# Seven quarter products in place of eight in the scores of a graph attention kernel

## The chip, the cores and the metric

The kernel runs on one core of one Trainium2 chip. The metric is the device time of one execution in microseconds; less is better. Beside it stands the span of a profiled execution, from its first to its last instruction. The engines are called PE (TensorE), DVE (VectorE), ACT (ScalarE), POOL (GpSimd) and SP (SyncE, which here only issues transfers).

## The reference

For 4096 rows of 512 columns, a graph attention layer and a mixture of experts, each added to its input:

```python
def gnn(query, key, value, adj):                      # query = layernorm(x)
    q, k, v = query @ Wq.T + bq, key @ Wk.T + bk, value @ Wv.T + bv
    s = (q @ k.T) / 4096 ** 0.5 * adj
    s = where(abs(s) < 1e-5, -1e9, s)
    return softmax(s) @ v @ Wm.T + bm

x = x + gnn(layernorm(x), key, value, adj)
y = layernorm(x)
gate = softmax(y @ Wg + bg); top 2 of 8 experts, their gates scaled to sum 1
x = x + sum over the two experts of gate * (y @ We[e].T + be[e])
```

All is in float32; the comparison needs float32 accuracy, so the kernel splits operands into float16 parts.

## The kernel before

A float32 operand is held as two float16 halves, high and low. A product of two such operands is three matmuls: high by high, high by low, low by high (`product`, three lines of matmuls for each 128 rows of the contraction). The weights Wq and Wk are folded into one matrix ahead, as are Wv and Wm, so that keys go into the scores as they come and only queries and values are projected.

*Setup and projection.* In 8 groups (`project(g)`) of 512 rows the kernel projects values into `v`, queries into `q_scratch` in DRAM, and splits 512 keys (one chunk) into `kT`. POOL computes `rstd` (an inverse square root) once a group.

*Attention.* The 4096 rows are 32 tiles of 128 (T = 32); the 4096 keys are 8 chunks of 512 (C = 8). PE's order is written out by hand in `attend(t)`: a score block of 12 matmuls (contraction 512 in four parts, three matmuls each) for each chunk of tile t, interleaved with a block of 12 matmuls of probabilities times values (`times_values`) for each chunk of tile t-1. Each score block goes to one of four PSUM banks. Then, for each chunk: DVE adds a constant of the row and multiplies with adjacency (`times_adj`, one operation), ACT takes the absolute value (`absolute`), DVE masks what is near zero and takes the maximum (`mask`, two operations). After the eighth chunk `softmax_bias` closes the tile. In the next tile ACT makes two exponentials for each chunk (`exponent`), DVE subtracts to make the low half (`low_half`), SP turns the probabilities with a transposing DMA (`turn_probs`), and PE multiplies them with the values.

*Routing.* Two tiles later the finished rows are normalized and routed: on DVE `residual`, `route_stats`, `route_rows`, `route_low`, `route_top2`, `route_gates`, `route_slots`; on POOL `inverse_deviation` (the `rstd` of the tile) and `scatter_rows`, which sends each row with an indirect DMA to a slot of its two experts, the second only after the first has landed; on PE `gate_logits` (8 small matmuls that need the turned row, `turn_rows` on SP) and `ranks` (2 small matmuls). `route_rows(t)` waits for the rstd of its tile and for the scatter of the tile before; `scatter_rows(t)` waits for `route_slots(t)`.

Every engine executes its list in the order written, and waits on counting semaphores. At the end the rows of each expert are gathered in blocks and multiplied with its weights. Tiles 2 to 17 also split the experts' weights beside (`piece_high`, `piece_low`).

In the kernel before, DVE closes a tile with these lines, and POOL's routing loop is this:

```python
                mask(t, 7)
                softmax_bias(t)
                if splits:
                    piece_low(t - 2, 3)
                if h is not None and not last:
                    route_slots(t - 2, h)
...
            with pool.Fori(0, TH) as t:
                inverse_deviation(t)
                scatter_rows(t, 0)
```

## Time and profile before

| | us |
|---|---|
| device time, median of 3 runs (lowest, highest) | 1799.52 (1799.22, 1800.54) |
| span of the profiled execution | 1802.0 |
| PE busy | 1767.0 |
| DVE busy | 1173.9 |
| ACT busy | 724.2 |
| POOL busy | 253.8 |

The profiled execution has no time of its own beside its span; the span is 2.5 us above the median of the runs. Busy times are sums over the whole span and engines work beside each other, so they don't add up to it. A matmul's row is longer than its slot, since matmuls are pipelined: the start-to-start distance of a run of them is what they cost.

### The profile page before, as it was taken

What the parts mean: (1) busy time and instruction counts of PE and PEld (TensorE: products, weight loads), DVE (VectorE), ACT (ScalarE), POOL (GpSimd) and SP (SyncE); (2) the same over time, 40 slices, a digit from 0 to 9 for tenths busy, and PEclk for the clock granted to TensorE, in tenths of its full rate; (3) what the DMA queues carried; (4) which work ended last, traced back from release to release, by engine and by line L of the source; (5) the groups of instructions that cost most, each with busy time, mean ns of one, the idle gap of its engine ahead of it and who ended that gap; (6) DMA issues with size and microseconds to landing.
All of it is one profiled execution on the core that took longest, in us unless ns stands there. A gap on an engine that the chain in (4) does not pass through costs nothing.

```text
span 1802.0 us, 33037 instructions
## 1 busy us (share of the span) xinstructions
PE 1767.0 (98%) x8614; PEld 820.4 (46%) x8614; DVE 1173.9 (65%) x3161; ACT 724.2 (40%) x1406; POOL 253.8 (14%) x285
## 2 busy tenths in 40 slices
PE   8999999999999999999999999999999999899996
PEld 3444444444444444444444444444444444344553
DVE  6888766666666666666666766666666666363542
ACT  4444444444444434434444343333333344123432
POOL 2000000101000000000011000000000000145565
PEclk9999999999999999999999999999999999999998
DMA  6455456677777777667676687777777778999997
GB/s 211 164 187 187 158 133 149 152 169 167 165 163 167 167 163 167 158 162 166 155 164 145 166 192 179 182 170 173 171 178 177 169 182 256 213 230 256 192 165 100
DMA packets 479308, 313.95 MB, mean 174 GB/s; under 512 B 366481, under 2 KB 382865, under 8 KB 479250
## 3 DMA queue, kind: packets, MB, share of 16 engines
q1 hardware_dynamic: 441650, 249.76, 58.0%
q0 software_dynamic: 16864, 38.35, 10.8%
q10 hardware_dynamic: 20736, 25.18, 4.8%
q8 instruction: 22, 0.36, 0.1%
q14 instruction: 36, 0.29, 0.1%
HBM read 151.10 MB, written 76.37 MB: 126 GB/s over the span
## 4 chain that ended last, share of the span: by engine, by line
PE 91%; DMA 3%; issue 3%; DVE 1%; POOL 1%; ACT 1%; SPq 0%; POOLq 0%; DVEq 0%; ACTq 0%
PE ps L1557 18%; PE ps L1559 18%; PE ps L1558 18%; PE ps L1670 11%; PE ps L1671 11%; PE ps L1672 11%; DMA work<-work 1%; DMA out<-val_region,tok_ids 1%; PE ps L1744 1%; PE ps L1614 1%; DMA work<-q_scratch 0%; DMA turned_rows<-work 0%; DVE work L1173 0%; PE ps L1680 0%; POOL out L723 0%
## 5 line engine op out<-in xcount | busy, mean ns | idle before, releaser
L1557 PE MATMUL ps<-key_region,work 128*128 128x512 f16 (+1 forms) x1220 | 462.4, 379 | 0.5 <-DMA work<-q_scratch 0.5
L1558 PE MATMUL ps<-key_region,work 128*128 128x512 f16 (+1 forms) x1220 | 462.4, 379 | 0.0
L1559 PE MATMUL ps<-key_region,work 128*128 128x512 f16 (+1 forms) x1220 | 462.4, 379 | 0.0
L1670 PE MATMUL ps<-val_region,work 128*128 128x512 f16 x1024 | 388.6, 379 | 12.1 <-DMA work<-work 10.2
L865 ACT ACTIVATE work<-work 128x512 f32<-128x512 f32 x256 | 161.3, 630 | 567.0 <-DVE work L1173 566.5
L1671 PE MATMUL ps<-val_region,work 128*128 128x512 f16 x1024 | 388.7, 380 | 0.0
L1672 PE MATMUL ps<-val_region,work 128*128 128x512 f16 x1024 | 388.5, 379 | 0.0
L1173 DVE SCALAR_TENSOR_TENSOR work<-ps,r_cur,work 128x512 f32<-128x512 f32 x256 | 191.8, 749 | 151.2 <-PE ps L1559 137.2
L1195 DVE TENSOR_TENSOR work<-work 128x512 f16<-128x512 f32 x256 | 176.4, 690 | 75.9 <-ACT work L878 75.8
L873 ACT ACTIVATE work<-work,exp_bias 128x512 f32<-128x512 f32 x256 | 181.4, 709 | 72.0 <-DVE exp_bias L1191 55.4
L1183 DVE CUSTOM_DVE_ANT_0 work<-work 128x512 f32<-128x512 f32 x256 | 177.3, 693 | 49.5 <-DVE work L1180 47.7
L1559 PEld LDWEIGHTS ps<-key_region,work 128*128 128x128 f16 x1220 | 119.4, 98 | 144.0
L1557 PEld LDWEIGHTS ps<-key_region,work 128*128 128x128 f16 x1220 | 119.4, 98 | 142.5 <-issue 4.1
L1558 PEld LDWEIGHTS ps<-key_region,work 128*128 128x128 f16 x1220 | 119.4, 98 | 138.6
L878 ACT ACTIVATE work<-work,exp_bias 128x512 f16<-128x512 f32 x256 | 180.7, 706 | 2.2 <-DMA work<-work 2.2
L1180 DVE TENSOR_SCALAR work<-work 128x512 f32<-128x512 f32 x256 | 109.2, 426 | 108.7 <-ACT work L865 103.9
L1670 PEld LDWEIGHTS ps<-val_region,work 128*128 128x128 f16 x1024 | 100.0, 98 | 130.3 <-DMA work<-work 11.4
L1672 PEld LDWEIGHTS ps<-val_region,work 128*128 128x128 f16 x1024 | 100.2, 98 | 121.4 <-issue 0.8
L1671 PEld LDWEIGHTS ps<-val_region,work 128*128 128x128 f16 x1024 | 100.1, 98 | 112.0 <-issue 0.6
L750 POOL COPY work<-gate 128x1 f32<-128x1 f32 x62 | 19.7, 317 | 870.1 <-DVE slots_u L1304 762.5
L786 POOL DMA_INDIRECT out<-val_region,tok_ids x78 | 120.8, 1549 | 86.4 <-DMA out<-val_region,tok_ids 47.2
L1004 ACT ACTIVATE val_region<-work,tok_gates 128x512 f32<-128x512 f32 x78 | 56.3, 722 | 158.2 <-DVE work L1509 131.9
(208 smaller groups left out, 1673.7 us busy)
## 6 DMA issues: line engine op xcount, KB each, us to landing
work<-in_adj SPq DMA_DIRECT2D x256, 256.0 KB, 3.0
turned_rows<-work SPq DMA_DIRECT2D x33, 256.0 KB
work<-in_valueT SPq DMA_DIRECT2D x8, 1024.0 KB, 6.7
work<-in_x SPq DMA_DIRECT2D x8, 1024.0 KB, 5.3
work<-in_keyT SPq DMA_DIRECT2D x8, 1024.0 KB, 5.4
q_scratch<-work SPq DMA_DIRECT2D x8, 1024.0 KB, 5.1
work<-q_scratch SPq DMA_DIRECT2D x32, 256.0 KB, 2.8
work<-in_x SPq DMA_DIRECT2D x32, 256.0 KB, 3.1
```

What stands on the lines that cost most here:

```text
L865: nc.scalar.activation(w[:, c * CW:(c + 1) * CW], s_adj[:, c % 2, :], ACT.Abs).then_inc(abs_done, 1)
L873: nc.scalar.activation(prob[:, c % 2, :], w[:, c * CW:(c + 1) * CW], ACT.Exp, bias=exp_bias[:, :], scale=1.0 / SS, accum_out=sum_part[:, c ...
L878: nc.scalar.activation(p_split[:, c, 0:CW], w[:, c * CW:(c + 1) * CW], ACT.Exp, bias=exp_bias[:, :], scale=1.0 / SS).then_inc(p_hi, 1)
L1173: nc.vector.scalar_tensor_tensor(s_adj[:, c % 2, :], s_bank(c), r_cur[:, :], adj_in[:, c % ADJ, :], ALU.add, ALU.mult).then_inc(s_read, 1)
L1183: nc.vector.tensor_tensor_reduce(out=masked, in0=s_adj[:, c % 2, :], in1=masked, scale=1.0, scalar=-3.0e38, op0=ALU.add, op1=ALU.max, accu ...
L1195: nc.vector.tensor_tensor(p_split[:, c, CW:2 * CW], prob[:, c % 2, :], p_split[:, c, 0:CW], ALU.subtract).then_inc(p_lo, 1)
L1557: nc.tensor.matmul(bank, st[0], mv[0], start=(k == 0), stop=False)
L1558: nc.tensor.matmul(bank, st[0], mv[1], start=False, stop=False)
L1559: last = nc.tensor.matmul(bank, st[1], mv[0], start=False, stop=(k == n - 1))
L1670: nc.tensor.matmul(bank, st[0], mv[0], start=first, stop=False)
L1671: nc.tensor.matmul(bank, st[0], mv[1], start=False, stop=False)
L1672: last = nc.tensor.matmul(bank, st[1], mv[0], start=False, stop=final)
```

## The change

Two neighbouring tiles A and B (rows t and t+1) and two key chunks a and b (0 and 1 after an even tile, 6 and 7 after an odd one) form a two-by-two block product, with the contraction of 512 cut in two halves. Written plainly it is eight quarter products (one tile, one chunk, half the contraction: 6 matmuls each). The change computes it with seven, from sums and differences of query halves and of key halves. In tile t PE runs products 1, 2, 5, 6, 3, 7, 4; chunks at places 6 and 7 of tile t and at places 0 and 1 of tile t+1 come of them. The chunks at places 2 to 5 stay plain score blocks. The last tile has no partner tile behind it.

What comes with it:

- POOL forms the four query sums of a pair in `query_sums`: 18 operations of 128 rows by 256 columns in each tile, each waiting for the one before; 13 of them end the sums that product5, 6 and 3 need, and then, between the 13th and the 14th, stands the `inverse_deviation` of an earlier tile. POOL also takes the addition of `c_row` to `x_res` (`residual_base`) from DVE.
- POOL forms the key sums once, in projection groups 2 to 5 (`key_sums`), and stores them in DRAM; SP loads six 256 KB pieces of them in each tile into a ring of three places (`key_sum`). The key chunks are loaded in another order for that.
- DVE joins the products: three additions (`join_base`, `join_fifth`, `join_next`) a tile, and for the four joined chunks `times_adj` is an addition and a multiplication in place of one operation.
- ACT copies product 1 out of its bank (`keep_first`) and writes the high half of the probabilities itself ahead of the other exponential.
- `route_slots` moves on DVE: from the end of a tile behind `softmax_bias` to the next tile behind `mask(t, par, 1)`.
- Buffers are laid out anew: probabilities in four places in place of eight, scores in two banks for the plain blocks and five for the products.

The diff, cut to its core:

```diff
-    ADJ, PTR, SB, LAG = 4, 4, 4, 2
+    ADJ, PTR, PS, TR = 4, 4, 4, 3
+    PAIR_STEPS, PAIR_FIRST, JOINS = 18, 13, 7
+    UNITS = ((0, 1), (6, 7))
+    ORDERS = ((7, 6, 2, 3, 4, 5, 0, 1), (1, 0, 2, 3, 4, 5, 6, 7))
...
@@ SP
+            def key_sum(t, u, i):
+                b, second = i % TR, i // TR
...
+                sp.dma_start(t_ring[:, b].rearrange("p h n -> p (h n)"), t_dram[u, i]).then_inc(t_loaded[b], 16)
...
@@ POOL
+            def key_sums(u, k, i):
+                a, b = UNITS[u]
+                pool.wait_ge(key_lo, key_group(b) + 1)
...
+                for at, (chunk, row) in enumerate(((a, k), (b, k), (b, 2 + k), (a, 2 + k))):
+                    step(nc.gpsimd.tensor_tensor(key_f[:, at], kT[:, chunk, 0, row], kT[:, chunk, 1, row], ALU.add))
...
+            for g in range(G):
                 pool.wait_ge(var_done, g + 1)
                 nc.gpsimd.tensor_tensor(rstd[:, :], var_eps[:, :], neg_half[:, :], ALU.pow).then_inc(rstd_done, 1)
+                if 2 <= g < 6:
+                    key_sums(int(g < 4), g % 2, g - 2)
...
+            def query_sums(t, par, between=None):
+                n = [0]
+                def step(ins, wait=True):
+                    n[0] += 1
+                    ins.then_inc(pair_step, 1)
+                    if wait:
+                        pool.wait_ge(pair_step, t * PAIR_STEPS + n[0])
+                        settle()
+                def split(s):
+                    step(nc.gpsimd.tensor_copy(q_pair[:, s, 0], f))
+                    step(nc.gpsimd.tensor_tensor(q_pair[:, s, 1], f, q_pair[:, s, 0], ALU.subtract))
...
+                    pool.wait_ge(joined, t * JOINS)
+                    settle()
+                    pool.wait_ge(s_mm, t * C + 1)
...
+                step(nc.gpsimd.tensor_tensor(f, b_hi1, b_hi2, ALU.add), False)
+                step(nc.gpsimd.tensor_tensor(f2, b_lo1, b_lo2, ALU.add))
+                step(nc.gpsimd.tensor_tensor(f, f, f2, ALU.add))
+                split(0)
+                step(nc.gpsimd.tensor_tensor(f, f, a_hi1, ALU.subtract))
+                step(nc.gpsimd.tensor_tensor(f, f, a_lo1, ALU.subtract))
+                split(1)
+                step(nc.gpsimd.tensor_tensor(f, a_hi2, f, ALU.subtract))
+                step(nc.gpsimd.tensor_tensor(f, f, a_lo2, ALU.add))
+                split(3)
+                if between is not None:
+                    inverse_deviation(between)
+                step(nc.gpsimd.tensor_tensor(f, a_hi1, b_hi1, ALU.subtract), False)
+                step(nc.gpsimd.tensor_tensor(f2, a_lo1, b_lo1, ALU.subtract))
+                step(nc.gpsimd.tensor_tensor(f, f, f2, ALU.add))
+                split(2)
...
-            with pool.Fori(0, TH) as t:
-                inverse_deviation(t)
-                scatter_rows(t, 0)
+            with pool.Fori(3, TH + 2, 2) as t:
+                scatter_rows(t - 3, 0)
+                query_sums(t, 1, t - 2)
+                residual_base(t - 1)
+                scatter_rows(t - 2, 0)
+                query_sums(t + 1, 0, t - 1)
+                residual_base(t)
...
@@ DVE
+                if c == 6:
+                    dve.wait_ge(first_kept, t + 1)
+                else:
+                    dve.wait_ge(joined, t * JOINS + before)
+                settle()
+                nc.vector.scalar_tensor_tensor(to, product_banks[product], row_const, kept, ALU.add, ALU.add).then_inc(joined, 1)
...
+                nc.vector.tensor_tensor(to, to, adj_part, ALU.mult).then_inc(s_read, 1)
...
+                join_next(t - 1)
+                times_adj(t, par, 0)
+                low(0)
+                times_adj(t, par, 1)
+                low(1)
+                mask(t, par, 0)
+                low(2)
+                mask(t, par, 1)
+                if slots_h is not None:
+                    route_slots(t - 3, slots_h)
+                low(3)
+                times_adj(t, par, 2)
+                low(4)
+                mask(t, par, 2)
                 if h is not None:
                     residual(t - 2)
                     route_stats(t - 2)
+                times_adj(t, par, 3)
+                low(5)
...
+                mask(t, par, 3)
+                times_adj(t, par, 4)
                 if h is not None:
                     route_rows(t - 2)
+                low(6)
+                mask(t, par, 4)
+                low(7)
                 if h is not None:
                     route_low(t - 2, h)
-                mask(t, 4)
+                inverse_sum(t - 1)
+                times_adj(t, par, 5)
...
-                if h is not None and not last:
-                    route_slots(t - 2, h)
...
@@ PE
+            def product5(t, par):
+                a, b = UNITS[par]
+                pe.wait_ge(pair_step, t * PAIR_STEPS + PAIR_FIRST)
...
+                quarter(product_banks[5], list(zip(sums_of(0), keys_of(b, 0)))).then_inc(p_mm, 1)
...
-            def attend(t, routes):
+            def attend(t, par, routes):
+                old = lambda c: times_values(t - 1, 1 - par, c)
+                scores(t, par, 2)
+                if routes:
+                    times_values(t - 2, par, 7)
+                scores(t, par, 3)
+                scores(t, par, 4)
+                old(0)
+                scores(t, par, 5)
+                old(1)
+                product1(t, par)
+                product5(t, par)
+                old(2)
+                if routes:
+                    gate_logits(t - 2)
+                product2(t, par)
+                product6(t, par)
+                old(3)
+                if routes:
+                    ranks(t - 2)
+                product3(t, par)
+                old(4)
+                product7(t, par)
+                old(5)
+                product4(t, par, 0)
+                old(6)
+                product4(t, par, 1)
```

## Rows read from the trace of the kernel before

**Rows 1.** The page, busy time: us, share of the span, instructions of each engine.
```profile
PE 1767.0 (98%) x8614; PEld 820.4 (46%) x8614; DVE 1173.9 (65%) x3161; ACT 724.2 (40%) x1406; POOL 253.8 (14%) x285
```

**Rows 2.** The page, the chain that ended last: shares of the span by line.
```profile
PE ps L1557 18%; PE ps L1559 18%; PE ps L1558 18%; PE ps L1670 11%; PE ps L1671 11%; PE ps L1672 11%; DMA work<-work 1%; DMA out<-val_region,tok_ids 1%; PE ps L1744 1%; PE ps L1614 1%; DMA work<-q_scratch 0%; DMA turned_rows<-work 0%; DVE work L1173 0%; PE ps L1680 0%; POOL out L723 0%
```

**Rows 3.** The same chain in order of time: start us, us, what.
```profile
438.14 0.23 PE ps L1670
...
980.19 0.24 PE ps L1670
```

**Rows 4.** PE's timeline in one tile: start us, us drawn, instruction.
```profile
938.36 0.38 PE L1670 MATMUL ps<-val_region,work 128*128 128x512 f16 x1
...
940.73 0.38 PE L1672 MATMUL ps<-val_region,work 128*128 128x512 f16 x1
```

**Rows 5.** DVE's timeline: route_slots, then a score addition, low half and mask.
```profile
940.36 0.16 DVE L1296 TENSOR_TENSOR slot_of<-ps,next_slot 128x8 f32<-128x8 f32 x1
...
941.35 0.16 DVE L1304 CAST slots_u<-slots_f 128x2 uint32<-128x2 f32 x1
...
944.99 0.75 DVE L1173 SCALAR_TENSOR_TENSOR work<-ps,r_cur,work 128x512 f32<-128x512 f32 x1
945.66 0.68 DVE L1195 TENSOR_TENSOR work<-work 128x512 f16<-128x512 f32 x1
946.44 0.43 DVE L1180 TENSOR_SCALAR work<-work 128x512 f32<-128x512 f32 x1
...
947.68 0.75 DVE L1173 SCALAR_TENSOR_TENSOR work<-ps,r_cur,work 128x512 f32<-128x512 f32 x1
```

**Rows 6.** POOL's timeline of one tile: scatter_rows, then the rstd of the next tile.
```profile
941.68 0.18 POOL L750 COPY work<-gate 128x1 f32<-128x1 f32 x1 [24.95 <-DVE slots_u L1304]
942.70 1.05 POOL L753 DMA_INDIRECT slots<-work,slots_u  x1 [0.84 <-POOL work L750]
947.51 0.29 POOL L750 COPY work<-gate 128x1 f32<-128x1 f32 x1 [3.76 <-DMA slots<-work,slots_u]
948.62 1.27 POOL L753 DMA_INDIRECT slots<-work,slots_u  x1 [0.82 <-POOL work L750]
957.24 0.57 POOL L738 TENSOR_TENSOR rstd<-var_eps,neg_half 128x1 f32<-128x1 f32 x1 [7.35 <-DVE var_eps L1231]
```

**Rows 7.** Waits: us in total, times, longest.
```profile
POOL work L750 <- DMA slots<-work,slots_u: 107.4, 31, 5.2
```

**Rows 8.** POOL's groups by form: count, busy us, mean ns of one, idle before.
```profile
L738 POOL TENSOR_TENSOR rstd<-var_eps,neg_half 128x1 f32<-128x1 f32 x32 | 19.2, 601 | 344.3 <-DVE var_eps L1231 344.3
...
L709 POOL MEMSET pad_row<- 128x514 f32 x1 | 0.5, 533 | 0.0
...
L711 POOL TENSOR_SCALAR_AFFINE_SELECT tri<-tri 128x128 f32<-128x128 f32 x1 | 0.3, 294 | 0.1
...
L708 POOL MEMSET tri<- 128x128 f32 x1 | 0.2, 205 | 0.1
```

**Rows 9.** POOL's timeline at the start: an operation that waits for the one before.
```profile
1.24 0.29 POOL L700 TENSOR_SCALAR_AFFINE_SELECT ident<-ident 128x128 f32<-128x128 f32 x1 [0.24 <-POOL ident L698]
```

**Rows 10.** DVE's timeline: route_rows and route_low of one tile.
```profile
918.97 0.55 DVE L1240 TENSOR_SCALAR work<-work,moments,rstd 128x512 f32<-128x512 f32 x1
...
922.09 0.68 DVE L1248 TENSOR_TENSOR work<-work 128x512 f16<-128x512 f32 x1
```

**Rows 11.** DMA issues: count, median us from issue to landing.
```profile
work<-work SPq DMA_TRANSPOSE x288, 3.8
```

**Rows 12.** Windows: stretch, busy us of each engine, PE clock, DMA share, GB/s.
```profile
380.00:1560.00 1180.00, 1167.42 (x5644) 530.03 (x5642) 776.94 (x2182) 476.62 (x1002) 101.08 (x140) 1.00 0.74 173
...
62.00:85.00 23.00, 23.00 (x116) 11.46 (x115) 20.18 (x40) 10.76 (x15) 1.08 (x2) 1.00 0.56 193
```

**Rows 13.** PE's longest wait, and the window behind it (columns as in rows 12).
```profile
1536.97 0.61 PE L1670 MATMUL ps<-val_region,work 128*128 128x512 f16 x1 [8.81 <-DMA work<-work]
...
1537.00:1540.00 3.00, 3.00 (x8) 1.07 (x9) 0.00 (x0) 0.67 (x1) 0.00 (x0) 0.50 1.09 221
```

More of the change, by code:

```diff
@@ L883, in _ @@
+            for c in range(6, C):
+                absolute(0, 0, c)
             act.wait_ge(q_stored, G * 16)
@@ L947, in attend @@
                     load_piece(t - 2, 2)
-                absolute(t, 6)
+                if not last:
+                    keep_first(t)
                 if splits:
@@ new lines, in scores, with quarter @@
+                product(bank, [((q[:, 0, k, :], q[:, 1, k, :]),
+                                (kT[:, chunk, 0, k, :], kT[:, chunk, 1, k, :]))
+                               for k in range(KC)]).then_inc(s_mm, 1)
+            def quarter(bank, pairs, starts=True, ends=True):
+                n = len(pairs)
+                for k, (st, mv) in enumerate(pairs):
+                    nc.tensor.matmul(bank, st[0], mv[0], start=(starts and k == 0), stop=False)
+                    nc.tensor.matmul(bank, st[0], mv[1], start=False, stop=False)
+                    last = nc.tensor.matmul(bank, st[1], mv[0], start=False, stop=(ends and k == n - 1))
+                return last
@@ L1711, in _ @@
+            for c in range(6):
+                scores(0, 0, c)
+            pe.wait_ge(proj_lo, G * 8)
+            product1(0, 0)
+            product5(0, 0)
+            product2(0, 0)
+            product6(0, 0)
+            product3(0, 0)
+            product7(0, 0)
+            product4(0, 0, 0)
+            product4(0, 0, 1)
+            pe.wait_ge(proj_lo, G * 8)
+            attend(1, 1, False)
+            pe.wait_ge(wg_lo, 2)
             pe.wait_ge(halves_ready, 1)
-            with pe.Fori(2, T - 1) as t:
-                attend(t, True)
+            with pe.Fori(2, T - 3, 2) as t:
+                attend(t, 0, True)
+                attend(t + 1, 1, True)
@@ L1762, in _ @@
             for c in range(C):
[L1763 removed]
+                times_values(T - 1, 1, c)
                 if c == 6:
```

760 lines of the change are left out of this document (496 added, 264 removed).

## Prediction

> **What bounds the kernel now.** I read the page first: engine shares, then the chain that ended last. The reader is to see TensorE (PE) busy 98% of a 1802.0 us span [rows 1] and 91% of the chain on it, 54% in the three lines of the split product, which the scores use, and 33% in those of probabilities times values [rows 2]. Then the chain in order of time: the same value matmul comes back in every tile, and from the first of 14 such rows to the last, 13 tiles, it moves from 438.14 to 980.19 us, 41.70 us a tile [rows 3]. The PE timeline shows why: from 938.36 to 940.73 us it starts 12 matmuls in 11 steps of 0.2155 us (a single one is drawn 0.38 us long, so the last lands 0.16 us after its slot) [rows 4]. A tile has 8 score and 8 value blocks of 12 matmuls: 192 x 0.2155 = 41.38 us, and 0.32 us for the routing matmuls. So every tile is matmul slots without a gap. VectorE (DVE) is busy 777 of 1180 us of the attention stage, ScalarE 477, GpSimd (POOL) only 101, the DMA engines 74% [rows 12]. What DVE, ScalarE and POOL add costs nothing while it stays beside PE; what makes PE wait is paid in full.
>
> **What the change takes away.** Seven quarter products of 6 matmuls stand for eight: 186 matmuls a tile, 1.29 us less, in the 31 tiles 0 to 30: 40.1 us. If nothing else happened: 1802.0 - 40.1 = 1761.9 us.
>
> **What it adds, off PE.** DVE: four separate multiplications by adjacency and three joins a tile, less the addition to x_res. A score addition takes 0.67 us start to start, the next full-width operation 0.78 with its wait [rows 5]; 7 x 0.7 - 0.7 = 4.2 us on 777/1180 x 41.7 = 27.5 us: 32 of 41, beside PE. ScalarE: one more copy of a bank on 17 us. SyncE (SP): six more 256 KB transfers a tile; 173 GB/s x 41.7 us are 28 such now [rows 12], so the DMA engines would go from 74% to 0.74 x 34/28 = 90%, hidden but near the edge. Setup: POOL builds the key sums in groups 2 to 5, 16 operations of 512 columns each time, some 20 us of a group's 22.5; DVE is busy 20.2 of 23 us there [rows 12], and POOL's rstd of the next group stands behind the sums. Between 0 and 30 us over four groups; I take 8.
>
> **What it adds on POOL, and the loop that it closes.** Before, POOL's scatter of routed rows and its rstd had nothing behind them. Now POOL's order in tile t is: scatter_rows(t-3), 13 operations of query_sums(t), rstd of tile t-2, 5 operations more, residual_base. PE's product5(t) waits for the 13. DVE's route_rows(t-2) waits for that rstd, and DVE's queue is in order: low halves, masks and adjacency products of the tile stand behind it. gate_logits(t-2), in the middle of PE's tile, waits for the rows that come of it. And scatter_rows(t-3) waits for route_slots(t-3), which moved: it was the last thing of DVE's tile, now it stands behind mask(t, 1), and so behind times_adj(t, 1), which needs the last matmul of product4(t-1). Each link leads to the next and the last to the first, one tile later. So the period cannot be less than the sum along it. From the end of product4(t-1), time 0:
>
> - to the slots: 0.2 us to DVE; the score addition and the multiplication 0.67 + 0.78; low, mask, low, mask at 0.62 and 1.24 each (946.44 to 947.68) [rows 5]; route_slots 940.36 to 941.51, 1.15. Sum 6.5.
> - the scatter: 941.51 to 949.89 us, copy, indirect DMA, a wait of 3.8 until the first landed, copy, indirect DMA: 8.4 [rows 6]; over 31 tiles the wait averages 107.4/31 = 3.5 [rows 7]. I take 8.1.
> - 13 operations of 128x256, ten with two operands and three copies. No row of before has one. Below: the memsets (205 ns at 128 columns, 533 at 514: 96 + 0.85 each) give 0.31 us. Above: a one-column tensor_tensor by power took 0.60, plus 256 at 1.5 ns: 1.0. The affine select, which reads one operand, took 294 ns at 128, 1.5 ns a column over the fixed 96 [rows 8]; a second operand adds to that, and I take 0.6 for two and 0.35 for a copy. Twelve of them wait for the one before: 0.24 us at the kernel's start [rows 9], 0.84 between copy and indirect DMA at the most [rows 6]; I take 0.25. 10 x 0.6 + 3 x 0.35 + 12 x 0.25 = 10.1. Lowest 13 x 0.31 + 12 x 0.17 = 6.1, highest 10 + 1.8 + 12 x 0.4 = 16.6.
> - rstd: 0.17 + 0.57 [rows 6]: 0.75.
> - route_rows 0.6, low, mask, low 2.5, route_low 0.7 [rows 5, 10]: 3.8.
> - SP and the transposing DMA: 0.15 + 3.8 [rows 11]: 4.0.
> - PE from gate_logits to the end of product4: 0.25 + 78 matmuls x 0.2155 = 17.1.
>
> Sum: 6.5 + 8.1 + 10.1 + 0.75 + 3.8 + 4.0 + 17.1 = 50.4 us against 41.7 before. PE's own tile, 186 x 0.2155 + 0.3 = 40.4 us, no longer sets the pace: it reaches product5 after 90 matmuls, 19.4 us, but the sums are there at 24.7: 5.3 us idle; and gate_logits again, due at 19.4 + 5.3 + 3.9 = 28.6, rows there at 33.3: 4.7 more. Without the 13 operations the loop is 40.3, so they would have to take under 1.4 us together, 0.11 each, for no loss; POOL's copy of a single column took 0.18 [rows 6]. That is why the sign does not hang on their price.
>
> **TensorE's clock.** After the one long idle time of the attention stage, 8.8 us, the granted clock was 0.50 (1.2 GHz) for the next 3 us, and 8 matmuls started in them where 14 do at 2.4 GHz [rows 13]: 6 x 0.2155 = 1.3 us lost. Whether 5 us of idle does the same is not shown. Only a fall after the second wait lies on the loop; between 0 and 1.3, and as the wait in the row was much the longer, I take 0.8 us a tile: 51.2.
>
> **The sum.** The loop is closed in tiles 3 to 30, 28 of them: 28 x (51.2 - 41.7) = 266. Tiles 0 to 2 save 3 x 1.29 = 4. Setup 8. 1802.0 + 266 - 4 + 8 = 2072 us on the profiled span, which is 2.5 above the median of the runs: 2069.
>
> **Rivals.**
> 1. POOL is beside the path after all, and the saved matmuls show: 1802.0 - 40.1 + 8 - 2.5 = 1767 us. One mechanism would do it: route_slots(t-3) and so the scatter come early enough that the 13 operations end by 19.4 us and the rows reach gate_logits by 23.3. For it: POOL is idle 91% of the attention stage. Against it: the order in which the queues are written; from slots at 6.5 the scatter alone ends at 14.6, and the decision falls at 1.4 us for 13 operations. Chance 0.08.
> 2. POOL and DVE hinder each other. DVE stands idle from about 15 us to the rstd, so the 13 operations run almost alone; but 5 more and residual_base run beside low, mask, low, route_low, five DVE operations on the loop. If each waits for one POOL operation of 0.6 us, and the 13 meet a few of DVE's, it is 3 to 4 us a tile: 28 x 3.5 + up to 30 in setup = 2069 + 98 + 22 = 2190 us. For it: almost all those DVE operations read SBUF twice. No row of before has both engines at wide work. The Trainium skill's page SBUF — State Buffer (section SBUF: two separate sides) says that a DVE operation with two SBUF inputs, or in a two-port mode, and a GpSimd operation exclude each other for a whole instruction; that rule would give this rival, and no run here shows it yet. Chance 0.27.
> 3. POOL's operations are near the floor, and the clock stays at 2.4 GHz: loop 50.4 - 4.0 = 46.4: 1802.0 + 28 x 4.7 + 4 - 2.5 = 1935 us. Chance 0.12.
> 4. DMA: 90% of share at a tile of 40 us might delay transposed probabilities and turn rival 1 into no change, 1800; at 50 us a tile the share is 74% again and it adds nothing. Chance 0.02.
>
> **Numbers.** The forecast, the loop at 50 to 53 us, has 0.51; rival 2 0.27; rival 3 0.12; rivals 1 and 4 0.08 and 0.02. Within 0.2% is about what a measurement of this kernel can tell from no change. Slower 0.90, same 0.02, faster 0.08. The range takes the forecast and rivals 2 and 3: 1925 at the low end (rival 3 with a shorter scatter); at the high end 2250, a loop of 57 to 58 us, 28 x 16 above before, which is 1.1 us for each two-operand operation in place of 0.6, or the hindrance in full. Above it and below it together about 0.18.
>
> **What would show it.** The profile after must show: 186 matmuls a tile; two PE waits in each tile, product5 released by POOL's 13th sum and gate_logits by the transposing DMA, some 5 us each; DVE idle about 10 us before route_rows, released by POOL's rstd; POOL busy some 60% with 18 sums a tile; a tile of about 51 us; SP and ScalarE not among the long releasers. Wrong it would be if PE waits for POOL are short, or PE is again 98% busy; if POOL's sums take 0.9 us or more where DVE works beside them, rival 2; if the clock is 0.5 over many microseconds of each tile, the clock term is too small.

## The result, and the profile after

| | before | changed |
|---|---|---|
| device time, median (lowest to highest) | 1799.37 us (1797.66 to 1800.54) | 2264.13 us (2256.5 to 2278.41) |
| ratio | | 1.259, 95% interval 1.255 to 1.264 |
| span of the profiled execution | 1802.0 us | 2260.9 us |

The change is 465 us slower; the forecast was 270 us slower, and the time lies 14 us above the upper end of its range. The page of the changed kernel, busy time and the granted clock in 40 slices:

```profile
PE 1873.3 (83%) x8428; PEld 825.7 (37%) x8428; DVE 1394.6 (62%) x3346; ACT 746.1 (33%) x1437; POOL 766.6 (34%) x954
...
PEclk9998999998898889989988889999999898989999
```

PE issues 186 matmuls fewer than before [rows 1] (6 in each of 31 tiles, as forecast) and is busy 83% where it was 98%. No engine is full: the time is in waits. Some waits of the changed kernel, on DVE and PE (us in total, times, longest):

```profile
DVE work L1518 <- POOL rstd L873: 305.0, 29, 12.5
...
PE ps L1969 <- POOL work L916: 154.1, 28, 7.4
...
PE ps L2065 <- DMA work<-work: 133.1, 30, 6.2
...
DVE work L1341 <- POOL rstd L862: 22.7, 8, 7.5
...
PE ps L1969 <- DMA work<-key_sums: 18.2, 4, 12.5
```

The first three are those that were forecast: DVE waits 10.5 us a tile for the rstd behind the 13th sum, PE 5.5 us at product5 (5.3 forecast) and 4.4 us at gate_logits (4.7 forecast). How long a tile is, the operation that closes each tile on DVE tells (timeline, start and duration): tile 2, and tile 30, 28 tiles later.

```profile
362.57 0.15 DVE L1463 TENSOR_SCALAR exp_bias<-row_max 128x1 f32<-128x1 f32 x1
...
1941.17 0.15 DVE L1463 TENSOR_SCALAR exp_bias<-row_max 128x1 f32<-128x1 f32 x1
```

(1941.17 - 362.57)/28 = 56.4 us a tile; 51.2 were forecast, and the same two operations of the kernel before lie 41.8 apart (314.38 and 1484.99). One turn of the loop in the changed kernel, from slots to slots, with the row that ends each link:

```profile
994.86 0.16 DVE L1582 CAST slots_u<-slots_f 128x2 uint32<-128x2 f32 x1
...
995.19 0.19 POOL L891 COPY work<-gate 128x1 f32<-128x1 f32 x1 [31.63 <-DVE slots_u L1582]
...
1002.00 0.98 POOL L894 DMA_INDIRECT slots<-work,slots_u  x1 [0.82 <-POOL work L891]
1003.00 0.83 POOL L932 TENSOR_TENSOR work<-work 128x256 f32<-128x256 f16 x1
...
1012.77 0.67 POOL L916 TENSOR_TENSOR work<-work 128x256 f16<-128x256 f32 x1 [0.18 <-POOL work L915]
1013.77 0.57 POOL L873 TENSOR_TENSOR rstd<-var_eps,neg_half 128x1 f32<-128x1 f32 x1 [0.34 <-POOL work L916]
1014.47 0.80 DVE L1518 TENSOR_SCALAR work<-work,moments,rstd 128x512 f32<-128x512 f32 x1 [9.41 <-POOL rstd L873]
1015.19 1.15 DVE L1469 TENSOR_TENSOR work<-work 128x512 f16<-128x512 f32 x1
...
1019.14 1.68 DVE L1526 TENSOR_TENSOR work<-work 128x512 f16<-128x512 f32 x1
1024.09 0.28 PE L2065 MATMUL ps<-wg_split,work 128*128 128x16 f16 x5 [4.38 <-DMA work<-work]
...
1042.65 0.38 PE L1971 MATMUL ps<-work 128*128 128x512 f16 x1
...
1043.21 0.75 DVE L1421 SCALAR_TENSOR_TENSOR work<-ps,r_cur,work 128x512 f32<-128x512 f32 x1 [0.54 <-PE ps L1971]
...
1049.36 0.16 DVE L1582 CAST slots_u<-slots_f 128x2 uint32<-128x2 f32 x1
```

Where a link passes from one engine to another, the first row that waited names the link before it (in brackets, with the us of idle time): POOL's copy the slots, the rstd the 13th sum, route_rows the rstd, gate_logits the transposing DMA, the score addition (line 1421) the last matmul of product4. The other rows follow on their own engine. The chain closes, as forecast. The same links measured in all of tiles 3 to 30, against the terms of the forecast:

| link | forecast, us | mean of 28, us |
|---|---|---|
| end of product4 to the slots | 6.5 | 7.1 |
| slots to the end of the second indirect DMA | 8.1 | 9.0 |
| 13 query sums on POOL | 10.1 | 10.1 |
| rstd | 0.75 | 0.9 |
| route_rows to the end of route_low | 3.8 | 6.5 |
| SP and transposing DMA | 4.0 | 3.3 |
| gate_logits to the end of product4, with the clock | 17.1 + 0.8 | 19.6 |
| sum | 51.2 | 56.5 |

The 459 us of the span are 28 x (56.4 - 41.8) = 408 in these tiles and 51 around them: the first exp_bias is at 274.3 us (241.4 before), so 33 in setup and tile 0; tiles 1 and 2 take 40.3 + 48.0 for 30.4 + 42.5, 15 more; tile 31 takes 46.3 for 35.7, 11 more; what follows is 8 shorter.

Two places of the tile show where links grew. DVE's low half (line 1469) takes 1.15 us at 1015.19 and route_low 1.68, where the same operations took 0.68 [rows 5, 10]; POOL's later five sums and residual_base run beside them. And the clock (stretch, busy times, granted clock, DMA share, GB/s), behind each of the two PE waits of this tile:

```profile
1010.00:1015.00 5.00, 1.44 (x4) 0.58 (x5) 0.53 (x1) 0.00 (x0) 3.96 (x8) 0.60 0.00 0
1015.00:1020.00 5.00, 4.70 (x16) 1.61 (x13) 4.82 (x8) 0.94 (x2) 4.13 (x5) 0.72 0.00 0
1020.00:1025.00 5.00, 0.92 (x11) 0.56 (x12) 3.48 (x10) 1.23 (x2) 0.27 (x1) 0.96 0.56 121
1025.00:1030.00 5.00, 5.00 (x18) 1.95 (x16) 2.00 (x12) 0.62 (x2) 0.00 (x0) 0.69 1.06 223
```

Behind these two waits, of 4.7 and 4.4 us, eight to ten matmuls start 0.425 us apart in place of 0.2155: the 1.2 GHz level, for 3.5 to 4.5 us. Over tiles 3 to 30 the slow steps add 4.1 us to PE's work in a tile.

### The profile page after: what moved, and what is told of

Same layout as the page of the kernel before. It is cut to its first block and busy times, and to the rows that moved or that the text cites. A ratio compares the mean times of both kernels' runs of the same rounds, so it can differ in the third digit from the quotient of the medians.

```text
span 2260.9 us, 35460 instructions
## 1 busy us (share of the span) xinstructions
PE 1873.3 (83%) x8428; PEld 825.7 (37%) x8428; DVE 1394.6 (62%) x3346; ACT 746.1 (33%) x1437; POOL 766.6 (34%) x954
## 5 line engine op out<-in xcount | busy, mean ns | idle before, releaser
L2055 PE MATMUL ps<-val_region,work 128*128 128x512 f16 x1024 | 403.9, 394 | 7.7 <-DMA work<-work 3.7
L2056 PE MATMUL ps<-val_region,work 128*128 128x512 f16 x1024 | 399.7, 390 | 0.0
L2057 PE MATMUL ps<-val_region,work 128*128 128x512 f16 x1024 | 396.8, 388 | 0.0
L1851 PE MATMUL ps<-key_region,work 128*128 128x512 f16 (+1 forms) x724 | 278.2, 384 | 27.9 <-DVE work L1410 27.7
L1852 PE MATMUL ps<-key_region,work 128*128 128x512 f16 (+1 forms) x724 | 277.7, 384 | 0.0
L1853 PE MATMUL ps<-key_region,work 128*128 128x512 f16 (+1 forms) x724 | 277.2, 383 | 0.0
L1969 PE MATMUL ps<-key_region,work 128*128 128x512 f16 x248 | 117.0, 472 | 154.1 <-POOL work L916 154.1
L1518 DVE TENSOR_SCALAR work<-work,moments,rstd 128x512 f32<-128x512 f32 x31 | 24.6, 793 | 309.4 <-POOL rstd L873 305.0
L1455 DVE CUSTOM_DVE_ANT_0 work<-work 128x512 f32<-128x512 f32 x256 | 183.8, 718 | 48.8 <-DVE work L1452 48.8
L1469 DVE TENSOR_TENSOR work<-work 128x512 f16<-128x512 f32 x256 | 206.5, 807 | 11.5 <-ACT work L1100 8.4
L1452 DVE TENSOR_SCALAR work<-work 128x512 f32<-128x512 f32 x256 | 130.7, 510 | 62.3 <-ACT work L1080 61.5
L2055 PEld LDWEIGHTS ps<-val_region,work 128*128 128x128 f16 x1024 | 103.9, 101 | 152.1 <-issue 39.2
L2057 PEld LDWEIGHTS ps<-val_region,work 128*128 128x128 f16 x1024 | 102.7, 100 | 130.8 <-issue 17.3
L2056 PEld LDWEIGHTS ps<-val_region,work 128*128 128x128 f16 x1024 | 103.4, 101 | 128.3 <-issue 19.7
L1421 DVE SCALAR_TENSOR_TENSOR work<-ps,r_cur,work 128x512 f32<-128x512 f32 x124 | 92.9, 749 | 76.4 <-PE ps L1971 64.0
L2065 PE MATMUL ps<-wg_split,work 128*128 128x16 f16 x256 | 11.9, 174 | 133.1 <-DMA work<-work 133.1
L1971 PE MATMUL ps<-key_region,work 128*128 128x512 f16 x248 | 121.3, 489 | 0.0
```

Source lines behind the costliest of these rows:

```text
L1452: nc.vector.tensor_scalar(masked, masked, THRESHOLD * SS, NEG * SS, ALU.is_lt, ALU.mult).then_inc(mask_done, 1)
L1455: nc.vector.tensor_tensor_reduce(out=masked, in0=s_adj[:, c % 2, :], in1=masked, scale=1.0, scalar=-3.0e38, op0=ALU.add, op1=ALU.max, accu ...
L1469: nc.vector.tensor_tensor(p_place(t, c)[:, CW:2 * CW], w[:, chunk * CW:(chunk + 1) * CW], p_place(t, c)[:, 0:CW], ALU.subtract).then_inc(p ...
L1851: nc.tensor.matmul(bank, st[0], mv[0], start=(k == 0), stop=False)
L1852: nc.tensor.matmul(bank, st[0], mv[1], start=False, stop=False)
L1853: last = nc.tensor.matmul(bank, st[1], mv[0], start=False, stop=(k == n - 1))
```

## The experiments

Each was timed against the kernel before on the same chip; "tile" is the mean distance of exp_bias over tiles 3 to 30.

| run | what differs | time, us | ratio to before (95%) | tile, us |
|---|---|---|---|---|
| changed kernel | | 2264.1 | 1.255 to 1.264 | 56.4 |
| e1 | slots at the tile's end | 1999.4 | 1.108 to 1.113 | 47.1 |
| e2 | products wait for 5, 9, 13 sums | 2260.9 | 1.251 to 1.259 | 56.2 |
| e3 | POOL's later work waits for route_low | 2205.5 | 1.222 to 1.228 | 54.3 |
| e4 | e2, rstd behind the fifth sum | 2084.1 | 1.153 to 1.159 | 49.8 |
| e5 | 20 + 16 extra matmuls in the waits | 2262.7 | 1.252 to 1.262 | 56.1 |
| e6 | slots right behind the ranks | 2020.9 | 1.120 to 1.126 | 47.8 |
| e7 | e6 with e4 | 2017.7 | 1.118 to 1.123 | 47.8 |
| e8 | 20 + 32 extra matmuls | 2251.0 | 1.248 to 1.255 | 55.7 |
| e9 | e7 without the sums | 1903.7 | 1.053 to 1.058 | 43.4 |
| e10 | DVE's loops written out | 2254.1 | 1.247 to 1.252 | 55.9 |
| e11 | rstd inside the key sums | 2269.0 | 1.254 to 1.260 | 56.3 |
| e12 | before, with extra POOL work in tiles 0 to 15 | 1817.3 | 1.006 to 1.010 | 43.0 in tiles 4 to 16 |

**Is it one loop?** e2 takes away the longer of the two PE waits and leaves the loop; e4 also moves the rstd, which takes eight sums out of the loop; e1 cuts it.

```diff
# e2
-                pe.wait_ge(pair_step, t * PAIR_STEPS + PAIR_FIRST)   # product5
+                pe.wait_ge(pair_step, t * PAIR_STEPS + 5)
+                pe.wait_ge(pair_step, t * PAIR_STEPS + 9)            # product6
+                pe.wait_ge(pair_step, t * PAIR_STEPS + PAIR_FIRST)   # product3
# e4: as e2, and
                 split(0)
+                if between is not None:
+                    inverse_deviation(between)
...
                 split(3)
-                if between is not None:
-                    inverse_deviation(between)
# e1
-                if slots_h is not None:
-                    route_slots(t - 3, slots_h)      # behind mask(t, par, 1)
...
                 softmax_bias(t)
+                if h is not None and not last:
+                    route_slots(t - 2, h)
```

> product5 waits only for the 5 sums that it needs, product6 for 9, product3 for 13; in the changed kernel product5 waits for all 13. Theory loop: the wait at product5 (5.5 us a tile, 154 us in all) goes to near nothing, but gate_logits still waits for rows that come of the rstd behind the 13th sum, so its wait grows by the same 5.5 us (133 to about 285 us in total), and the time stays at 2264, within 30 us. Theory of separate stalls (each wait is paid by itself): the time falls by the wait that is gone, to about 2110 us.

> The changed kernel with its late route_slots, but the three products wait for 5, 9 and 13 sums, and the rstd of tile t-2 stands behind POOL's fifth sum, not the thirteenth. Theory loop: eight operations (six of 0.67 and two of 0.40 us, each with 0.18 of wait: 6.2 us) leave the chain, so the tile falls by as much: 28 x 6.2 = 175 us, time about 2090 us. Taking away the wait of product5 alone brought nothing; if the rstd's place does no more, the loop theory has the wrong links, and the time stays at 2260.

> route_slots(t-2) stands again at the end of DVE's tile, behind softmax_bias; nothing else differs from the changed kernel. Theory loop: the tile of 56.4 us (mean of tiles 3 to 30) is one closed chain, and its only link that needs the end of the tile before is route_slots behind times_adj of the product4 chunk. With the slots some 12 us earlier the chain is cut: both PE waits (154 and 133 us in total) fall below 40 us each, the tile goes to 41 to 44 us, the time to 1800 to 1890 us. Theory throughput (DVE and POOL hinder each other so much that DVE's own work fills the tile, and the order of the queues is not the cause): the tile stays at 50 us or more, the time above 2050 us.

e2: no gain. The wait of product5 is gone, and gate_logits waits for the sum of both and more (waits of e2):

```profile
PE ps L2067 <- DMA work<-work: 334.9, 30, 12.7
```

The sum of both was 287 us. The 48 us beyond it are PE's own work that has become shorter: without the wait at product5 the slow steps behind it are gone, and they add 2.3 us a tile in place of 4.1.

e4: 2084 us where 2090 was expected. e1: 265 us less, so the moved route_slots closed the loop; but 47.1 us a tile and not the 41 to 44 of the expectation. Both waits fell under 40 us as expected (the one at product5 left the list), and others came up (some waits of e1):

```profile
PE ps L1851 <- DVE work L1410: 86.6, 28, 6.4
PE ps L1969 <- DMA work<-key_sums: 28.3, 10, 15.5
PE ps L2065 <- DMA work<-work: 19.6, 16, 4.0
```

**Do POOL and DVE hinder each other?** e3 keeps the later sums and residual_base out of the stretch in which DVE is on the loop.

```diff
                     inverse_deviation(between)
+                    pool.wait_ge(row_lo, between + 1)
+                    settle()
```

> POOL's five later sums and residual_base wait until route_low of the same tile is done, so that they no longer run beside low, mask, low, route_low on DVE. Theory contention: the stretch from the end of route_rows to the end of route_low, 5.56 us in every tile, falls to about 3.2 us (0.68, 0.43 + 0.18 + 0.75, 0.68, 0.68 undisturbed), and with it the loop: 28 x 2.4 = 67 us, time 2190 to 2205 us. Theory that something else (ScalarE's exponentials, semaphores) sets the 5.56 us: no change, 2264 us, or some us more for the added wait.

e3: 59 us less, by an added wait. From the end of route_rows to the end of route_low it is 3.1 us in place of 5.6 in every tile, and its rows are undisturbed again (timeline of e3):

```profile
1003.90 0.69 DVE L1471 TENSOR_TENSOR work<-work 128x512 f16<-128x512 f32 x1
...
1004.57 0.68 DVE L1528 TENSOR_TENSOR work<-work 128x512 f16<-128x512 f32 x1
```

What the link gave back did not all arrive: the turn of the loop is 3.6 us shorter in tiles 20 to 30, but less than 1 us in tiles 5 to 16. There PE comes to a new wait at the ranks, for DVE (34.5 us in 14 times between 430 and 1190 us, 0.5 in one in the changed kernel), and gate_logits to product4 takes 21.1 us in place of 19.2.

e12 measures the hindrance by itself, in the kernel before.

```diff
+            def extra_sums(t, first, end):
+                for n in range(first, end):
+                    if n % 3 == 2:
+                        ins = nc.gpsimd.tensor_copy(extra[:, 1].bitcast(F16)[:, 0:256], extra[:, 0])
+                    else:
+                        ins = nc.gpsimd.tensor_tensor(extra[:, 0], extra[:, 0], extra[:, 1], ALU.add)
+                    ins.then_inc(extra_step, 1)
+                    pool.wait_ge(extra_step, t * 18 + n + 2)
...
             with pool.Fori(0, TH) as t:
                 inverse_deviation(t)
+                extra_sums(t, 0, 10)
                 scatter_rows(t, 0)
+                extra_sums(t, 10, 18)
```

> The kernel before the change, with 18 operations of 128x256 on POOL (12 with two operands, 6 copies, each waiting for the one before, on a scratch row of zeros that nobody reads) in the routing of tiles 0 to 15: ten behind the rstd, eight behind the scatter. Nothing waits for them but POOL's own next rstd. Theory of waits: POOL's work costs only what waits for it; DVE's operations beside it get longer (low half from 0.69 to 0.8 us or more), but DVE has 14 us of slack a tile, so the time stays within 0.5% of 1802, tiles of 41.7 us. Theory hindrance alone: DVE falls behind PE, and 16 tiles of 3 us or more give 1850 or more.

e12: 0.8% slower, 42.6 to 43.4 us in tiles with the extra work and 41.7 behind them: near the first theory, though outside its 0.5%. Some groups of DVE from 400 to 1000 us, count, busy us, mean ns; first before, then e12:

```profile
L1173 DVE SCALAR_TENSOR_TENSOR work<-ps,r_cur,work 128x512 f32<-128x512 f32 x116 | 86.9, 749 | 64.7 <-PE ps L1559 58.7 <-DVE r_cur L1166 3.3 <-DVE picked L1290 2.6
L1195 DVE TENSOR_TENSOR work<-work 128x512 f16<-128x512 f32 x120 | 82.8, 690 | 30.9 <-ACT work L878 30.9
...
L1180 DVE TENSOR_SCALAR work<-work 128x512 f32<-128x512 f32 x115 | 49.0, 426 | 48.1 <-ACT work L865 45.7 <-issue 0.5
```

```profile
L1213 DVE TENSOR_TENSOR work<-work 128x512 f16<-128x512 f32 x112 | 92.1, 832 | 19.6 <-ACT work L896 19.6
L1191 DVE SCALAR_TENSOR_TENSOR work<-ps,r_cur,work 128x512 f32<-128x512 f32 x112 | 83.4, 745 | 34.5 <-PE ps L1577 28.5 <-DVE r_cur L1184 3.3 <-DVE picked L1308 2.6
...
L1198 DVE TENSOR_SCALAR work<-work 128x512 f32<-128x512 f32 x112 | 72.1, 644 | 46.8 <-ACT work L883 46.5
```

The low half goes from 690 to 832 ns, the mask's first operation from 426 to 644; the operation that reads its first operand from PSUM keeps its length, 745 for 749. From the close of tile 3 to that of tile 16 DVE is busy 32.8 us a tile (426.5 us in 13) where it was 28.5 (370.2): 4.3 us a tile more. DVE has that much to spare in the kernel before; 1.3 us a tile shows, most of it at PE's first value matmul, which waits for DVE's residual (18.8 us in 17 times).

The Trainium skill's page SBUF — State Buffer (section SBUF: two separate sides) has a rule for this: a DVE operation in a two-port mode, or with two SBUF inputs where the GpSimd operation reads SBUF, and the GpSimd operation hold a shared port pair in turn, each for its whole length. The rows agree as far as they go: what grew works from SBUF to SBUF (low half, mask's first operation), and what reads PSUM did not (745 ns). One addition with two SBUF inputs, to x_res, kept its 693 ns in both kernels; the runs show which operations grow, not what holds them.

**Is the clock on the loop?** e5 and e8 fill the waits with matmuls into columns that nobody reads.

```diff
                 product1(t, par)
+                if routes:
+                    filler(20)
                 product5(t, par)
                 old(2)
                 if routes:
+                    filler(16)        # e8: 32
                     gate_logits(t - 2)
```

> PE executes 20 extra matmuls of 448 columns ahead of product5's wait and 16 ahead of gate_logits' wait, into columns of a bank that nobody reads; the waits for POOL and for the rows stay. Theory clock: the matmuls behind the waits no longer run at the lower clock; the slow steps between gate_logits and the end of product4 (2.2 us a tile more than 78 x 0.2155 + 0.25) fall to below 0.6, and the loop by 1.6: 28 x 1.6 = 45 us, time about 2220 us; the granted clock of the span goes from 0.92 to above 0.97. Rival: the slow steps are not due to the idle time before them (shared SBUF reads, weight loads): no gain, and up to 20 us more where the extra matmuls end later than the wait.

> As the kernel with extra matmuls, but 32 instead of 16 ahead of gate_logits, so that PE is idle there for less than 1 us; 16 of them left 3.4 us idle, and the slow steps came behind it all the same, while those behind product5's wait were gone and nothing was won by that. Theory clock on the loop: the slow steps between gate_logits and the end of product4 fall from 2.2 to 0.3 us a tile, the time by 28 x 1.9 = 53 us, to about 2210 us. If the extra matmuls end later than the rows come, some us of it are given back; if the time stays at 2262, the clock is not on the loop.

e5: no gain, against the expectation. Behind product5 the slow steps were gone in 21 of 28 tiles, but product5 is not on the loop. Ahead of gate_logits 3.2 to 3.6 us of idle time were left in 21 tiles, and in 17 of them five to twelve matmuls behind it ran at the lower level as before; in the other seven 1.7 to 2.0 us were left, and none did. e8: with 32 the granted clock behind gate_logits is 1.00 (windows of e8 in one tile):

```profile
1025.00:1030.00 5.00, 4.60 (x30) 2.16 (x29) 1.91 (x6) 1.34 (x3) 0.00 (x0) 1.00 0.96 201
1030.00:1035.00 5.00, 4.20 (x22) 1.80 (x21) 3.25 (x16) 0.50 (x2) 0.00 (x0) 1.00 0.94 271
```

From gate_logits to the end of product4 it is then 17.25 us in every second tile of the first half (17.1 was forecast without the clock) and 17.9 to 18.3 in the others; over all tiles the link is 1.3 us shorter (18.3 for 19.6). Yet the time fell by 12 us from e5's, not 53. Gate_logits starts 0.4 us later behind the extra matmuls, and in most tiles with 17.25 the slots follow only 8 to 9.8 us after product4: there DVE is late by itself, so an earlier product4 is worth nothing.

**Why is DVE late in every second tile?** (Timeline of the changed kernel, one such tile.)

```profile
1093.99 0.15 DVE L1463 TENSOR_SCALAR exp_bias<-row_max 128x1 f32<-128x1 f32 x1
1097.40 0.69 DVE L1445 TENSOR_TENSOR work<-ps,work 128x512 f32<-128x512 f32 x1 [3.26 <-issue]
```

Between the last operation of one pass of DVE's loop (a pass is two tiles) and the first of the next stand 3.3 us in which it waits for nothing that the profile shows. Each of the ten turns of DVE's two loops has such a gap, 3.1 to 5.0 us long. The kernel before has no such wait over 0.2 us between 400 and 980 us; a pass of its loop is one tile, 147 instructions of DVE in the trace, and here it is 350. e10 writes the loops out.

```diff
-            with dve.Fori(4, TH + 1, 2) as t:
+            for t in range(4, TH + 1, 2):
...
-            with dve.Fori(TH + 5, T - 2, 2) as t:
+            for t in range(TH + 5, T - 2, 2):
```

> The changed kernel with DVE's two loops over pairs of tiles written out, so that DVE's program has no jump between tiles 4 and 30. In the changed kernel every second tile has 3.3 us between the last operation of a tile and join_next, with no releaser that the profile shows, and from the end of product4 to the slots 7.5 to 9.5 us in that tile, 6.5 in the other. Theory jump: all tiles have 6.5, so 13 tiles or so lose 1 to 3 us: 15 to 35 us less, time 2230 to 2250. Rival, the gap is a wait for a transfer or for ScalarE: no change, 2264.

e10: the wait is gone from the list (39.3 us in 25 times in the changed kernel), product4 to slots is 6.4 us in every tile, and the time falls by 10 us, 5 under the least expected (by the ratio to the kernel before on the same chip 18 us, within it). So the gap belongs to the turn. The trace also shows a transfer in it: in each of the ten gaps one or two packets of 8 KB of the queue that carries instructions begin, 1.1 us after the start of the one shown (DMA of the changed kernel, 1094 to 1097.4 us: packets, MB, share):

```profile
q14 instruction: 1, 0.01, 0.9%
```

Between 400 and 980 us this queue moves 26 packets in the changed kernel, 13 in e10 and none in the kernel before. The Trainium skill's page Advanced Engine Details and Errata (section ISA Cache) gives an engine's instructions a cache of two lines of 256; by that, a loop body that touches more than two lines would be fetched anew at each turn. The packets agree with that; that they fill the gap is likely, not shown, as the trace doesn't name the engine that they are for.

**Can the order be mended?** e6 and e7 shorten the loop that e1 left (slots, scatter, sums, rstd, rows, gate_logits, ranks, slots of the next tile).

```diff
                 if not last:
                     join_fifth(t)
+                if h is not None and not last:
+                    route_slots(t - 2, h)     # e6, in place of the tile's end in e1
```

> As the first kernel with early slots, but route_slots(t-2) stands behind join_fifth, right after the ranks, not at the end of the tile. In that kernel a second loop was left, slots to scatter to 13 sums to rstd to rows to gate_logits to ranks to the slots of the next tile: 1.2 + 5.9 + 0.5 + 11.7 + 1.4 + 3.1 + 4.8 + 3.3 + 15.2 = 47.1 us, its tile. Theory routing loop: the last link falls from 15.2 to 7 us, the loop to 39, under PE's own 40.4: tile 41 to 44 us, time 1840 to 1910 us. Theory DVE full (36 us busy of 46 and some 4 of short waits, stretched by POOL): tile stays at 45 or more, time above 1950 us.

> Slots behind join_fifth, and also the three products wait for 5, 9 and 13 sums and the rstd stands behind the fifth sum. Theory routing loop: it is 6 to 7 us shorter than with the slots moved alone; if the loop still set the tile there, up to 5 us a tile more are won, and PE (40.4) or DVE (about 40 to 43) is the bound: time 1800 to 1870 us. If the kernel with the slots moved alone is already bound by DVE's own list, both take the same time within 15 us.

Neither gained: about 20 us more than e1. So that loop was not what held e1, or was no longer alone. In e7 low halves take 884 ns from 400 to 1000 us, the mask's first operation 661. The chain that ended last reaches back to tile 29 only. In that tile it runs down DVE's list to route_low and then down SP's queue to a key sum that a product waits for; in tile 30 it runs from route_low over the turned row to gate_logits and the products (rows of e7's chain, in order of time):

```profile
1617.35 0.66 DVE work L1421
...
1638.48 1.02 DVE work L1526
1639.58 1.23 SPq L588
...
1657.13 2.68 DMA work<-key_sums
1659.86 0.39 PE ps L1969
...
1660.87 0.76 DVE work L1421
...
1682.00 1.02 DVE work L1526
1683.10 3.04 DMA work<-work
1686.19 0.36 PE ps L2067 x8
...
1703.83 0.76 DVE work L1421
```

Tile 30 shows a loop of its own, and the means of tiles 3 to 30 show it in all of e7 (e9 is the next run, without the sums):

| link | e7, us | e9, us |
|---|---|---|
| end of product4 to route_rows, on DVE | 17.7 | 15.5 |
| route_rows to the end of route_low | 5.6 | 4.6 |
| SP and transposing DMA | 3.4 | 4.1 |
| gate_logits to the end of the next product4 | 21.0 | 19.2 |
| sum | 47.8 | 43.4 |

In e7 route_rows no longer waits for the rstd in any tile: DVE's own list, in its order, stands between product4 and the row. DVE waits for product4 in 24 of 28 tiles, and gate_logits for the row in 21. In e9 gate_logits waits in two tiles, so there this loop is no longer closed.

e9 takes the sums out of that kernel; its products use the sums of tile 2, so its result is not that of the reference and only its time is read.

```diff
+            def no_sums(t, par, between):
...
+                pool.sem_inc(pair_step, 5)
+                inverse_deviation(between)
+                pool.sem_inc(pair_step, 13)
...
-                query_sums(t, 1, t - 2)
+                no_sums(t, 1, t - 2)
```

> As the kernel with slots behind join_fifth and the rstd behind the fifth sum, but POOL's 18 sums are left out in tiles 3 to 30 (the products use the sums of tile 2, so the joined scores are not those of the reference); order, waits, residual_base, scatter and transfers stay. With both loops cut that kernel took 2018 us, 43 to 51 us a tile. Theory POOL and DVE share their time (DVE's 32 us of undisturbed work and the sums' 14 us cannot lie beside each other: 46): without the sums DVE's operations have their undisturbed length (low half 0.68 us, mean 0.94 now), the tile goes to 41 to 43 us, the time to 1820 to 1880 us. Theory order (joins, transfers and short waits on DVE and SP set 46 us by themselves): at most 40 us less, 1980 us or more.

e9: 114 us less than e7 and 43.4 us a tile, with DVE's operations near their own length (groups of e9, 400 to 1000 us):

```profile
L1481 DVE TENSOR_TENSOR work<-work 128x512 f16<-128x512 f32 x112 | 78.8, 704 | 2.9 <-ACT work L1112 2.9
...
L1464 DVE TENSOR_SCALAR work<-work 128x512 f32<-128x512 f32 x111 | 48.3, 435 | 22.2 <-ACT work L1092 21.8
```

It ends above the expected 1820 to 1880: setup and the first tiles cost it the 33 + 15 us that they cost the changed kernel, and PE waits 53.8 us in 27 times for key sums. So even with the sums at no cost this form is 5.6% slower than before.

**The setup.** In the changed kernel DVE waits 22.7 us for an rstd that stands behind POOL's key sums.

```diff
+                    if j == (None, 2, 1, None)[i]:     # ahead of a split of key_sums
+                        next_rstd(3 + i)
...
-                pool.wait_ge(var_done, g + 1)          # behind key_sums
-                nc.gpsimd.tensor_tensor(rstd[:, :], var_eps[:, :], neg_half[:, :], ALU.pow).then_inc(rstd_done, 1)
+                if not 3 <= g < 7:
+                    next_rstd(g)
```

> The changed kernel, but in projection groups 2 to 5 POOL's rstd of the next group stands inside the key sums (behind their last, second, first split and fourth addition), not behind them. Theory setup: DVE's four waits for the rstd (21.6 us in seven) and PE's behind them (19 us in five, and the slower matmuls after each) go, the first softmax_bias comes 10 to 20 us earlier than 274.3, and as the tiles behind it are one chain the whole time falls by as much: 2245 to 2255. Rival, the key sums then end later and ScalarE waits for them in group 6: no gain.

e11: no gain, as its rival said. DVE's wait halves (11.3 us), but the key sums end later, and ScalarE waits 4.9 us for a transfer of them; the first exp_bias is at 276.4 us (274.3 in the changed kernel).

## Why the prediction fell short

The sign was right, and so was the loop (e1, e2, e4), with the three forecast waits at their forecast places. The 13 sums took 10.1 us against 10.1, which is luck in part: an addition took 0.67 us where 0.6 was taken and a copy 0.40 for 0.35, but the wait for the one before 0.18 for 0.25. The estimate of 0.62 us from the Trainium skill's page GPSIMD Engine Reference (section Elementwise — side-by-side cycle accounting) is near that row too. That PE's two waits came out near their forecast length is luck too: the loop was 6 us longer than the 50.4 from which they were worked out, and PE's slow steps (4.1 us a tile) and its smaller waits took that up. POOL was busy 30% of tiles 3 to 30 (468.8 of 1578.6 us), not the 60% that the prediction looked for.

What failed is the size. Of the 189 us that the span's forecast was short (459 for 270), 142 are the loop (408 for 266) and 47 the edges (51 for 4). The terms:

- *route_rows, low, mask, low, route_low at 3.8 us.* They took 6.5, the largest miss of the loop: the forecast's sum put the hindrance of DVE by POOL at nothing. Rival 2 had the mechanism (five DVE operations beside POOL's five), 3 to 4 us a tile; e3 wins back 2.7 us of the link and 59 us of the time, 2.1 us a tile. The prediction's own sign for rival 2, sums of 0.9 us or more beside DVE, showed: the third of the five later sums took 0.95 on average. The price belonged in the forecast's own sum, as both engines were known to be at work there.
- *The clock at 0.8 us, at most 1.3.* The upper bound came from one row [rows 13], six slots lost in a window of 3 us; behind waits half as long the lower level went on for longer than that window. Without one outlier gate_logits to product4 is 19.2, 2.1 more than its slots. e8 takes 1.3 of it away, but little of the time follows, since DVE is late in every second tile.
- *The slots 6.5, the scatter 8.1.* 7.1 and 9.0. The first is the turn of DVE's loop (e10: 6.4); it was not in the forecast at all, and the kernel before has no such gap. The 0.9 of the scatter is the wait for the landing of the first indirect DMA, 4.4 us on average (135.3 us in 31 waits) for 3.5 [rows 7]; why it lands later was not tried.
- *An outlier.* In tile 19 PE waits 12.5 us for a key sum. SP's timeline shows why: eight transfers of pads stand ahead of it.

```profile
1324.62 9.78 SPq L667 DMA_DIRECT2D slots<-slots  x8
1334.53 0.49 SPq L529 DMA_DIRECT2D work<-key_sums  x1
```

  The prediction had counted SP's transfers by their bytes (rival 4), not by what can stand ahead of one in the queue.
- *Setup 8 (bounded by 30), tiles 0 to 2 at -4, the last at nothing.* 33 with tile 0, +15, and +3 for tile 31 with what follows. This put the time outside the range: its upper end was a loop of 57 to 58 us, which 56.4 stayed under, but with nothing added at the edges, and the edges cost 51. Of the setup's part e11 moved one wait and gained nothing; what sets it stays open.

Rival 1's condition was near the truth: with early slots the loop opens. But 1767 was out of reach, and this the prediction did not see: it took PE for the only other bound. Behind the first loop stands the second, through DVE's own list to the row that gate_logits needs: e7 stays at 47.8, and e6 at the same length; what holds e1 at 47.1 was not taken apart. DVE is not full there (busy 36.4 us of 47.8 in e7, 32.1 in e9): what counts is the part of its list ahead of the row, and there POOL's sums cost 3.2 us (23.3 for 20.1, e7 to e9). PE's part is 1.8 longer with them; there it waits at the ranks for DVE 43.9 us in 18 times, 8.3 in five in e9. No run cuts this second loop by another means. In numbers, rounded, and in this order of taking things away, the span's 459 us are 28 x (56.4 - 47.8) = 241 for the loop (changed kernel to e7), 28 x (47.8 - 43.4) = 123 for the sums (e7 to e9), 28 x (43.4 - 41.8) = 45 for what is left of the change's order and transfers, and 51 at the edges. How that 45 splits between SP's queue and DVE's joins stays open; of PE's waits in e9, 53.8 us are for key sums and 18.1 for DVE's score additions. Rival 3 fell on the sums' price, and rival 4 was not needed: the DMA share was 0.62 in tiles 3 to 30.

No version beats the kernel before.

## What to carry to other kernels

When an operation moves behind a step that needs the end of the previous tile, follow what it releases around to where it started: such a loop sets the period whatever engine is busy, and a wait taken out of it reappears at its next member (e2). When it is cut, look for the next loop before expecting the bound of the busiest engine: here one through DVE's list set 47.8 us where PE's own work is 40.4. Sum it with operations at the length they have beside the engine that works there, not alone. And give the edges (setup, first and last tiles) their own upper bound in the range: here the loop was inside it and the edges carried the time out.

## What the hardware showed beyond that

- Extra POOL work of 18 operations of 128x256 made DVE busy 4.3 us a tile longer (e12); operations reading PSUM were untouched (745 ns).
- In tiles 3 to 30 of the changed kernel PE had 56 waits of 3.6 to 7.4 us at product5 and gate_logits, and behind 55 of them five to fourteen matmuls started about 0.425 us apart. In e5, waits of 3.2 to 3.6 us at gate_logits were followed by such steps in 17 of 21 tiles, and in e8, with at most 0.6 us of idle time there, in none.
- A turn of DVE's loop of 350 instructions cost 3.1 to 5.0 us without a releaser, with one or two 8 KB packets of instructions beginning in it; written out, the gap was gone.
